# An FFT-mixing block on eight cores: the statistics read by quarters of groups, and two of three channel tiles of the kept pairs mixed ahead

**Profile.** How to read it: one execution, slowest core, us unless ns; L and a number is a source line. 1 busy time by engine, 2 the same in 40 slices (tenths; PEclk the granted TensorE clock), 3 DMA queues, 4 the chain that set the end, 5 groups by cost and what they waited for, 6 DMA issues and landing times.

```text
span 930.2 us, 9965 instructions; the slowest of 8 cores (911.0 to 930.2 us)
## 1 busy us (share of the span) xinstructions
PE 628.4 (68%) x3629; PEld 573.3 (62%) x3629; DVE 801.5 (86%) x939; ACT 409.1 (44%) x698; POOL 72.4 (8%) x83
## 2 busy tenths in 40 slices
PE   0165500000020099998988999999999999999997
PEld 0155400000020088898988999999999999998455
DVE  4688889788978738999999999999999999997883
ACT  0033300000010002546767678688787777765322
POOL 0000000000000000010230120120110101200001
PEclk9975555555555589999999999999999999988887
DMA  8999999999999800055698898898896987797607
GB/s 268 322 325 329 332 323 306 338 342 340 341 339 339 264 1 1 18 88 79 151 180 136 182 230 201 201 231 195 213 232 159 258 205 195 170 222 160 195 1 220
DMA packets 60484, 200.76 MB, mean 216 GB/s; under 512 B 27716, under 2 KB 29844, under 8 KB 41492
## 3 DMA queue, kind: packets, MB, share of 16 engines
q1 hardware_dynamic: 42340, 151.56, 49.8%
q0 software_dynamic: 18096, 48.57, 29.0%
HBM read 149.58 MB, written 25.36 MB: 188 GB/s over the span
## 4 chain that ended last, share of the span: by engine, by line
PE 30%; DMA 28%; DVE 27%; issue 9%; ACT 3%; SPq 1%; POOL 0%; DVEq 0%; ACTq 0%
DMA t_buf<-in_x_all 23%; DVE acc L1284 12%; DVE y L1169 8%; PE ps L748 6%; DMA acc<-tmp 5%; PE ps L802 5%; PE ps L711 4%; PE ps L712 3%; PE ps L713 3%; PE ps L680 3%; DVE tf L1240 2%; DVE acc L1299 1%; PE ps L779 1%; PE ps L783 1%; PE ps L782 1%
## 5 line engine op out<-in xcount | busy, mean ns | idle before, releaser
L1284 DVE SCALAR_TENSOR_TENSOR acc<-t_buf,taps,acc 128x2032 f32<-128x2032 f32 (+5 forms) x216 | 385.7, 1790 | 6.5 <-ACT acc L952 2.8
L1169 DVE BATCH_NORM_STATS2 y<-t_buf 128x6 f32<-128x512 f32 x366 | 224.2, 680 | 61.9 <-DMA t_buf<-in_x_all 56.9
L680 PE MATMUL ps<-dft_s,xt 128*128 128x128 f32 x822 | 132.0, 304 | 156.5 <-DMA xt<-in_x_px 156.5
L680 PEld LDWEIGHTS ps<-dft_s,xt 128*128 128x128 f32 x822 | 128.2, 220 | 163.0 <-DMA xt<-in_x_px 158.0
L711 PE MATMUL ps<-wi_hi,bx_hi 128*128 128x384 f32 x345 | 127.3, 369 | 1.5 <-DVE tf L1240 1.3
L845 ACT ACTIVATE bx_hi<-ps 128x384 fp32r<-128x384 f32 x115 | 56.7, 493 | 162.8 <-PE ps L680 159.6
L712 PE MATMUL ps<-wi_lo,bx_hi 128*128 128x384 f32 x345 | 117.4, 340 | 0.0
L713 PE MATMUL ps<-wi_hi,bx_lo 128*128 128x384 f32 x345 | 117.3, 340 | 0.0
L748 PE MATMUL ps<-dftt_s,tf 128*128 128x128 f32 (+1 forms) x816 | 108.7, 279 | 10.0 <-DVE tf L1240 10.0
L748 PEld LDWEIGHTS ps<-dftt_s,tf 128*128 128x128 f32 x816 | 105.9, 195 | 12.7 <-DVE tf L1240 12.6
L873 ACT ACTIVATE t_buf<-ps,beta 128x512 f32<-128x512 f32 (+1 forms) x102 | 69.7, 684 | 74.5 <-PE ps L748 74.1
(11 more groups left out here) (100 smaller groups left out, 794.5 us busy)
## 6 DMA issues: line engine op xcount, KB each, us to landing
t_buf<-in_x_all SPq DMA_DIRECT2D x88, 1024.0 KB, 16.1
xt<-in_x_px SPq DMA_DIRECT2D x68, 384.0 KB, 7.1
y<-in_x_own POOLq DMA_DIRECT2D x18, 1024.0 KB, 12.1
out<-y SPq DMA_DIRECT2D x18, 1024.0 KB, 7.2
tmp<-tmp POOLq DMA_DIRECT2D x12, 1024.0 KB, 8.2
acc<-tmp POOLq DMA_DIRECT2D x12, 1024.0 KB, 9.6
t_buf<-in_x_all SPq DMA_DIRECT2D x8, 256.0 KB, 14.6
y<-in_x_own POOLq DMA_DIRECT2D x3, 600.0 KB, 15.1
```

The costliest lines, as they stand in the source:

```text
L680: mm = nc.tensor.matmul(dft_bank(n)[:, k * P:(k + 1) * P], xt[:, u % XRING, q, k * P:(k + 1) * P], dft_s[:], start=(k == 0), stop=(k == KT ...
L1169: ins = nc.vector.bn_stats(bnst[:, at:at + 6], ring[:, n % RING, i * BN:(i + 1) * BN])
L1284: nc.vector.scalar_tensor_tensor(dst, src, weight, dst, ALU.mult, ALU.add).then_inc(tap[k], 1)
```

**Old kernel.**

| what | value |
|---|---|
| time, median of 3 runs | 916.41 us (916.3 to 929.61) |
| the profiled execution, slowest core (core 0) | span 930.2 us |
| its core 4 | span 917.3 us, mean granted TensorE clock 0.851 |
| busy share of the span: PE, PEld, DVE, ACT, POOL | 68%, 62%, 86%, 44%, 8% |
| DMA `t_buf<-in_x_all`, share of the chain that ended last | 23% |

**Task.**

```python
# x: (2, 384, 256, 256) f32
def _gn(v, G=32, eps=1e-5):          # mean and variance over 12 channels x the whole image
    g = v.reshape(B_, G, C_ // G, H_, W_)
    m = jnp.mean(g, axis=(2, 3, 4), keepdims=True)
    s = jnp.var(g, axis=(2, 3, 4), keepdims=True)
    return ((g - m) / jnp.sqrt(s + eps)).reshape(v.shape)

def conv(x, fft_filter, w_in, w_dw, w_out):   # P = 8, hid = 384
    t = jnp.einsum('bchw,oc->bohw', x, w_in)
    tp = t.reshape(b, hid, hb, P, wb, P)
    tf = jnp.fft.rfft2(tp, axes=(3, 5)) * fft_filter[None, :, None, :, None, :]
    t = jnp.fft.irfft2(tf, s=(P, P), axes=(3, 5)).reshape(b, hid, h, w)
    t = depthwise_3x3(t, w_dw, padding='SAME')
    x1, x2 = t[:, :hid // 2], t[:, hid // 2:]
    g = jax.nn.gelu(x1, approximate=False) * x2
    return jnp.einsum('bchw,oc->bohw', g, w_out)

x = x + conv(_gn(x), fft_filter, w_in, w_dw, w_out)
```

**Patch.** The image is read in four quarters instead of three channel tiles. A quarter is eight groups of 12 channels over all 128 partitions (16 partitions a group), in 24 chunks of 128 x 1952 floats, and `bn_stats` takes 488 columns. The channels are put in another order: each of the three channel tiles of the product holds one quarter's groups in full (12 rows of every 16) and a third of the channels of a fourth quarter (4 rows of every 16). The quarters are read in the order: own of tile 0, own of tile 1, shared, own of tile 2. After the third, mean and scale of the rows of tiles 0 and 1 are computed from chunk 73 on, between the `bn_stats` of the last quarter; `w_in` is scaled and split for those two tiles, and each of the 24 kept pairs gets the six matmuls of these tiles (`mix_early`). ScalarE stores the sums over the columns of `kept` that were read (`keep_partial`). After the read only tile 2 has its statistics, scale and split left; ScalarE writes each stored sum back to one of five PSUM banks (`seed`) and three matmuls are added (`mix`). `mean_share` is computed tile by tile and added up by VectorE. Three of the forward transforms (pairs 24 to 26) move behind the early mixing.

```diff
-BN = 512
-CHUNK = 2048
+LATE_BANKS = (0, 3, 4, 1, 2)
+PART = CH // 2
+QUARTERS, SHARED, LAST = 4, 2, 3
+SLOTS = GROUPS // QUARTERS
+LANES = P // SLOTS
 LEFT = H * W - STASH * P
-HEAD = LEFT % CHUNK
-SIZES = [HEAD] + LEFT // CHUNK * [CHUNK]
-NCHUNK = len(SIZES)
-IN_PIECES = KT * NCHUNK - 2
+PER_LANE = CPG * LEFT // LANES
+NCHUNK = 24
+CHUNK = PER_LANE // NCHUNK
+BN = 488
+PIECES = CHUNK // BN
+IN_PIECES = QUARTERS * NCHUNK - 2
 RING = 6
-SMALL_FROM, UNITS_FROM, SPLITS_AT = 2, 8, 8
-ENTRIES = 1 + LEFT // BN
-MERGED = 22
+SMALL_FROM, UNITS_FROM, SPLITS_AT, KEPT_AT = 2, 8, 8, 30
+EARLY_AT = (SHARED + 1) * NCHUNK + 1
+ENTRIES = NCHUNK * PIECES
+MERGED = 18
...
+MV_OF_QUARTER = (1, 0, 2, 3)
+def mv_of_kept(k):
+    return LAST + KT - k
+def last_late_pair(bank):
+    return max(n for n in range(STASH) if late_bank_of(n) == bank)
+def late_bank_of(n):
+    return LATE_BANKS[(n + 1) % len(LATE_BANKS)]
...
+        with nc.sbuf_tensor("partials", [P, KEPT, 2, CH], F32) as partials:
             pass
         acc = sb("acc", [P, KT, SR, SIDE])
         g1_hi = sb("g1_hi", [P, SR, SIDE], F32R)
@@ -321,6 +346,8 @@
         g2 = sb("g2", [P, SR, SIDE], F32R)
         y = sb("y", [P, KT, SR, SIDE])
         xt = sb("xt", [P, XRING, UNIT, CH])
+        with nc.sbuf_tensor("ring_partials", [P, 2, BXRING, CH], F32) as ring_partials:
+            pass
...
+        def partial_of(n):
+            if n < KEPT:
+                return [(partials[:, n, :, 0:PART], slice(0, CH))]
+            return [(ring_partials[:, i, n % BXRING, 0:PART], slice(i * PART, (i + 1) * PART)) for i in range(2)]
...
-                    k, c = n // NCHUNK, n % NCHUNK
-                    sp.dma_start(ring[:, n % RING, 0:SIZES[c]], x_all[k, c - 1] if c else x_head[k]
-                                 ).then_inc(chunk_in[n % RING], 16)
+                    sp.dma_start(ring[:, n % RING], x_all[n // NCHUNK, n % NCHUNK]).then_inc(chunk_in[n % RING], 16)
                     continue
-                for i in range(CHUNK // BN):
+                for i in range(PIECES):
                     piece = slice(i * BN, (i + 1) * BN)
-                    sp.dma_start(ring[:, n % RING, piece], x_all[n // NCHUNK, n % NCHUNK - 1, :, piece]
+                    sp.dma_start(ring[:, n % RING, piece], x_all[n // NCHUNK, n % NCHUNK, :, piece]
...
+            def group_sums(bank, of_stream, of_kept):
+                nc.tensor.matmul(ps[:, bank, 0:3], of_lanes, of_stream, start=True, stop=False)
+                nc.tensor.matmul(ps[:, bank, 0:2], of_own, of_kept[0], start=False, stop=False)
                 for k in range(KT):
-                    for c in range(KT):
-                        mm = nc.tensor.matmul(ps[:, bank, k:k + 1], wi[:, c, k * P:(k + 1) * P], gst[:, 11:12],
-                                              start=(c == 0), stop=(c == KT - 1))
+                    mm = nc.tensor.matmul(ps[:, bank, 2:3], of_shared, of_kept[1][k],
+                                          start=False, stop=(k == KT - 1))
                 mm.then_inc(gp, 1)
+            def last_sum(bank, of_stream, of_kept):
+                nc.tensor.matmul(ps[:, bank, 0:1], of_lanes, of_stream, start=True, stop=False)
+                nc.tensor.matmul(ps[:, bank, 0:1], of_own, of_kept, start=False, stop=True).then_inc(gp, 1)
+            def mean_share(c):
+                for k in range(KT):
+                    mm = nc.tensor.matmul(ps[:, 7, c * KT + k:c * KT + k + 1], wi[:, c, k * P:(k + 1) * P],
+                                          shift[:, c:c + 1], start=True, stop=True)
+                mm.then_inc(shared, 1)
...
+                if PRE <= n < PRE + F_BANKS:
+                    pe.wait_ge(tf_ready, last_late_pair(n % F_BANKS) + 1)
...
+            def mix_tile(bank, n, k, first, last):
+                hi = hi_of(n)[:, k * P:(k + 1) * P]
+                lo = lo_of(n)[:, k * P:(k + 1) * P]
+                nc.tensor.matmul(bank, hi, wi_hi[:, k], start=first, stop=False, skip_group_check=True)
+                nc.tensor.matmul(bank, hi, wi_lo[:, k], start=False, stop=False, skip_group_check=True)
+                return nc.tensor.matmul(bank, lo, wi_hi[:, k], start=False, stop=last, skip_group_check=True)
+            def mix_early(n):
+                pe.wait_ge(lo_ready, n + 1)
+                wait(pe, partial_kept, n - M_BANKS + 1)
+                if n == 0:
+                    pe.wait_ge(wi_split, 2 * (KT - 1))
+                for k in range(KT - 1):
+                    mm = mix_tile(mix_bank(n), n, k, k == 0, k == KT - 2)
+                mm.then_inc(partial_done, 1)
             def mix(n):
+                if n < STASH:
+                    pe.wait_ge(seeded, n + 1)
+                    if n == 0:
+                        pe.wait_ge(wi_split, 2 * KT)
+                    mix_tile(late_bank(n), n, KT - 1, False, True).then_inc(a_done, 1)
+                    return
                 pe.wait_ge(lo_ready, n + 1)
-                wait(pe, tf_ready, n - M_BANKS + 1)
+                if n < STASH + M_BANKS:
+                    pe.wait_ge(tf_ready, last_late_pair(F_BANKS + n % M_BANKS) + 1)
+                else:
+                    pe.wait_ge(tf_ready, n - M_BANKS + 1)
                 for k in range(KT):
-                    hi = hi_of(n)[:, k * P:(k + 1) * P]
-                    lo = lo_of(n)[:, k * P:(k + 1) * P]
-                    if n == 0:
-                        pe.wait_ge(wi_split, 2 * (k + 1))
-                    nc.tensor.matmul(mix_bank(n), hi, wi_hi[:, k], start=(k == 0), stop=False)
-                    nc.tensor.matmul(mix_bank(n), hi, wi_lo[:, k], start=False, stop=False)
-                    mm = nc.tensor.matmul(mix_bank(n), lo, wi_hi[:, k], start=False, stop=(k == KT - 1))
+                    mm = mix_tile(mix_bank(n), n, k, k == 0, k == KT - 1)
                 mm.then_inc(a_done, 1)
...
-            for n in range(PRE):
+            for n in range(STASH):
                 forward(n)
                 if n:
                     rest(n - 1)
+            rest(STASH - 1)
+            pe.wait_ge(stat_ready, SHARED + 1)
+            pe.wait_ge(few_made, 8 * KT)
+            group_sums(5, mv[:, 0:3, 0], (mv[:, 5:7, 0], [mv[:, mv_of_kept(k), 0:1] for k in range(KT)]))
+            pe.wait_ge(gs, 8)
+            group_sums(6, spread[:, 0:3], (spread[:, 3:5], [spread[:, 5 + k:6 + k] for k in range(KT)]))
+            for n in range(STASH):
+                mix_early(n)
+            pe.wait_ge(gs, 18)
+            pe.wait_ge(fil_ready, 1)
+            for c in range(KT - 1):
+                mean_share(c)
+            for n in range(STASH, PRE):
+                forward(n)
+                if n > STASH:
+                    rest(n - 1)
             rest(PRE - 1)
-            for n in range(2):
-                group_sum(n, 4 + n)
+            pe.wait_ge(stat_ready, QUARTERS)
+            last_sum(5, mv[:, LAST, 0:1], mv[:, mv_of_kept(KT - 1), 0:1])
+            pe.wait_ge(gs, 22)
+            last_sum(6, spread[:, 0:1], spread[:, 1:2])
             for n in pairs_of(0):
                 through_mixing(n)
-            mean_share(6)
+            pe.wait_ge(gs, 30)
+            mean_share(KT - 1)
...
+            def keep_partial(n):
+                act.wait_ge(partial_done, n + 1)
+                for dst, cols in partial_of(n):
+                    src = mix_bank(n)[:, cols]
+                    if n < KEPT:
+                        src = src.rearrange("p (a c) -> p a c", a=2)
+                    last = nc.scalar.activation(dst, src, ACT.Identity)
+                last.then_inc(partial_kept, 1)
+            def seed(n):
+                act.wait_ge(partial_kept, STASH)
+                act.wait_ge(lo_ready, PRE)
+                if n >= len(LATE_BANKS):
+                    act.wait_ge(tf_ready, n - len(LATE_BANKS) + 1)
+                for src, cols in partial_of(n):
+                    dst = late_bank(n)[:, cols]
+                    if n < KEPT:
+                        dst = dst.rearrange("p (a c) -> p a c", a=2)
+                    last = nc.scalar.activation(dst, src, ACT.Identity)
+                last.then_inc(seeded, 1)
...
-            for n in range(PRE):
+            for n in range(STASH):
                 evacuate_forward(n)
                 if n:
                     evacuate_rest(n - 1)
+            evacuate_rest(STASH - 1)
+            act.wait_ge(gs, 11)
+            nc.scalar.activation(root[:, 0:2], row_spread[:, 0:2], ACT.Sqrt).then_inc(ga, 1)
+            for n in range(STASH):
+                keep_partial(n)
+            for n in range(STASH, PRE):
+                evacuate_forward(n)
+                if n > STASH:
+                    evacuate_rest(n - 1)
             evacuate_rest(PRE - 1)
-            act.wait_ge(gs, 7)
-            nc.scalar.activation(gst[:, 5:6], gst[:, 4:5], ACT.Sqrt).then_inc(ga, 1)
+            for n in range(len(LATE_BANKS)):
+                seed(n)
...
```

(148 more changed lines are left out.)

83 lines of the change are left out of this document (19 added, 64 removed).

**Predicted.** Bounds: DMA late in the read, TensorE from near 320 us to the first depthwise operation, then VectorE. First window 9 to 10 us earlier, 2 to 3 us behind it: 916.4 less about 12.5 us, 904 us (896 to 913).

**Effect.** Change in run time: -1.1%.

| | kernel before | changed kernel |
|---|---|---|
| first set of runs, median | 916.36 us (913.79 to 929.61) | 905.61 us (904.16 to 906.0) |
| ratio, first set | | 0.9888, 95% interval 0.9871 to 0.9906 |
| second set, median | 916.78 us | 904.12 us (ratio 0.9861, 0.9834 to 0.9887) |
| spans of the cores in the profiled execution | 912.2 to 917.9 us (profiled again) | 899.3 to 902.4 us |

The kernel became 10.8 us faster, 1.1%. In some executions the cores of one die or of both show a lower granted clock and take longer: the ratios and the medians under Experiments leave these executions out, the medians of this table hold them, and as the first profile of the kernel before is such an execution, a second one of it ("profiled again") serves for the comparison of all eight cores.

What follows compares the result with a forecast made beforehand.

Steps and rivals of the forecast that it cites:

- the step that the forecast put first: Between the end of the read and the first depthwise window: fewer matmuls there start that window 9 to 10 us earlier.
- the forecast's 60 matmuls at 0.17 us: After the read, ten pairs ahead of the first window lose six matmuls each, 10 us of TensorE.
- the mean's share: Between the read and the first window: of the mean's 1.90 us about 1 us goes.
- The early mixing fits under the read: Before the read ends: 144 matmuls, 25 us or 46 us at the lower clock, end in time on idle TensorE.
- The lower clock at the hand-over: After the read: removed matmuls that ran at the lower clock give back 2 to 3 us more.
- the hand-overs between seed, mixing and filter: Ahead of the first window: poorly hidden hand-overs of three engines, and inverses at the lower clock, cost 3 to 4 us.
- the read would end when it did: In the image read: bound by DMA at 331 GB/s, ending near 320 us, with no gain counted.
- a slower read: Danger in the read: new lengths cut 331 GB/s by 6%, adding 19 us, about 923 us; over 2% slower 0.06.
- the remaining 14 pairs: Behind the first window's start: 84 fewer matmuls, 14 us of TensorE, shorten that part by only 2 to 3 us.

**Why the prediction was right, and which steps of it were not.**

The forecast was 904 us (896 to 913), a gain of 12.4 us and most likely within 2%; 905.61 us were measured, 10.8 us less than the 916.36 us of the kernel before. The main cause is the step that the forecast put first. Two of its terms were wrong, with opposite signs, and inside the first step two more cancelled.

**The main cause: six of nine matmuls of the kept pairs leave the way between the end of the read and the first depthwise window (window 0).** The forecast was that window 0 starts 9 to 10 us earlier. With the early mixing taken out of the changed kernel and all else left, the way is 31.6 us long; with it 21.6 us. The early mixing thus takes 10.0 us off it, which is the forecast's 60 matmuls at 0.17 us, and brings 0.7% of the whole time, about 6.4 us (7 to 9 us by other pairs of runs). The other 1.1 us (32.7 us in the kernel before) agrees with the mean's share, of which only 0.56 us of 1.90 are left on the way (forecast: about 1 us goes), less 0.2 us by which the first matmul now comes later behind the last aggregate (6.74 us instead of 6.54).

**The early mixing fits under the read.** It was forecast to need 25 to 46 us of the last 50 us. Core 4 of the changed kernel shows it from 265.47 to 293.40 us, 28 us, 22 us ahead of the last aggregate at 315.64 us. It did not slow the DMA, which moved 337 GB/s between 272 and 292 us.

**The lower clock at the hand-over was foreseen, but not what it does.** The forecast put a gain of 2 to 3 us on it and a loss of 3 to 4 us on the hand-overs between seed, mixing and filter and on inverses at the lower clock. Neither came at that size. TensorE works without a gap from its first matmul behind the read to the last inverse ahead of window 0, on all eight cores, so the hand-overs cost nothing. And the clock is low for longer, not shorter: 5.6 us behind the first matmul in the mean of the cores, where it had been 4.7 us. On core 4 the first matmuls take 0.32 us each at 0.50 of the clock, since TensorE had been idle from 298 us on; the fourth pair already runs at 0.17 us. On three of the eight cores the clock stays at 0.50 for 8.5 to 9.4 us, the first set of inverses takes 3.5 to 3.9 us instead of 2.8, and the way is 2 to 3 us longer (22.9 to 23.4 us instead of 20.4 to 20.9). The two terms cancelled in the forecast's sum, so the step came out well partly by luck. The Trainium skill, "TensorE: Matmul & The Clock Gate", "What's actually happening", says that a hardware block sets the clock by how busy the array has been recently, with 1.2 and 2.4 GHz as the two states to be seen. The trace of this execution agrees: the granted clock is 0.50 or 1.00, and on core 4 it was 0.50 at 351.82 us, behind idle stretches of TensorE of 3.15 and 5.51 us. A second execution of the changed kernel has 0.81 besides, for about 20 us of the early mixing.

**The step that failed, first: the read would end when it did.** The forecast took the read as bound by DMA over its whole length, from a row of its last 50 us, and named a slower read as the danger. It became faster. In the kernel before, VectorE had 9.6 us of small work in one piece at the end of the first channel tile (two chains that turn the kept pairs' statistics into an entry, and the aggregate of the tile between them). The ring of six chunks ran full, and the image came in at 306 and 302 GB/s between 120 and 160 us instead of 338. When the chains alone were moved away from the tile ends in the kernel before, the rate was 343 and 338 GB/s, the read ended 2.2 us earlier and the kernel took 2.6 us less (ratio 0.9972, 0.9962 to 0.9983). The changed kernel spreads the chains over three chunks and keeps them apart from the aggregates. In the set of runs with that experiment two kernels that are read by quarters ended the read 2.2 and 2.9 us earlier than the kernel before, and the quarter read without the early mixing gained 3.9 us as a whole. In the first set the changed kernel's read ended 5.2 us earlier; whether the rest of that is the change or the set is open.

**The step that failed, second: the remaining 14 pairs would bring 2 to 3 us more behind the first window.** The forecast gave this gain although its own row left VectorE only 1.8 us idle in 40. Instead 2.8 us were lost: from window 0 to the last window it took 538.6 us instead of 535.8, and 2.6 us of this lie between window 0 and window 3 (153.7 us instead of 151.1). The early mixing is what loses them: with the same quarter read and all mixing behind the read the figures were 536.1 and 150.4 us. Part of it is inside window 0. It lasts 33.2 us, 2.4 us more than without the early mixing; what stands there instead is a wait of VectorE of 2.7 us for ScalarE's GELU. ScalarE's timeline on core 4 of the changed kernel shows the way to that wait (start us, us, engine, line, what, and idle time ahead of it):

```profile
353.94 0.70 ACT L995 ACTIVATE t_buf<-ps,beta 128x512 f32<-128x512 f32 x1 [1.56 <-PE ps L827]
355.65 0.70 ACT L995 ACTIVATE t_buf<-ps,beta 128x512 f32<-128x512 f32 x1 [1.00 <-PE ps L827]
356.87 0.71 ACT L995 ACTIVATE t_buf<-ps,beta 128x512 f32<-128x512 f32 x1 [0.52 <-PE ps L827]
357.48 0.48 ACT L976 ACTIVATE ps<-partials 128x384 f32<-128x384 f32 x1
357.98 1.28 ACT L1110 ACT_TABLE_LOAD   x1
359.27 0.48 ACT L1110 ACTIVATE tmp<-acc 64x336 f32<-64x336 f32 x1
359.66 0.56 ACT L976 ACTIVATE ps<-ring_partials 128x192 f32<-128x192 f32 x2
360.17 0.50 ACT L1110 ACTIVATE tmp<-acc 64x384 f32<-64x384 f32 x1
```

Two things stand ahead of the second GELU half that were not there before: the copies into `t_buf` come spaced out, as the 24 inverses take 5.0 us at the lower clock instead of 2.9, and two seeds of 0.48 and 0.56 us stand in ScalarE's queue. What the clock costs is shown by two executions of the changed kernel. On core 4 that set of inverses ran once at 0.50 and once at 1.00: 5.01 and 2.94 us, VectorE's wait 2.73 and 1.17 us, window 0 33.50 and 31.94 us. So 1.56 us of the wait are the clock. The 1.17 us that remain fit the two seeds (1.04 us together), as the kernel without seeds and without the lower clock has no such wait; no run took out the seeds alone. To keep the clock up by added matmuls did not pay: with twelve full matmuls behind each of three pairs the set took 2.84 us, but it began 2.7 us late behind them and the wait was 3.2 us; with six matmuls on zeros the clock fell all the same. TensorE is freed of work here and gets slower by it, at the one place where others wait for it.

The table load of 1.28 us in that queue is named by the Trainium skill, "ScalarE: Activation LUTs", "What ACT_TABLE_LOAD costs", as about 1283 ns with a drain of about 1380 ns beside it. The trace agrees on the load. It shows no such drain: the load starts 0.02 us behind the end of the copy ahead of it, and the activation 0.01 us behind the end of the load. Here the measurement decides.

The rest of the loss is in window 2. It lasts 67.7 us in the changed kernel in the mean of the cores, 66.0 in the kernel before. There VectorE waits 3.3 us instead of 1.8 to 2.0 for ScalarE, and ScalarE 7.0 us instead of 5.5 to 5.7 for the DMA that adds two taps' products into `acc` (core 4). This DMA landed 10.6 to 11.1 us after its issue on all eight cores, where it had taken 8.7 to 9.5 us. In the two kernels with matmuls added to TensorE it took 8.7 to 9.6 us and window 2 lasts only 66 us, though windows 0 and 1 take longer there (87.2 and 88.3 us instead of 86.0). Window 3 is not held at a fixed distance from window 0, however: when the clock stayed up on core 4 and window 0 was 1.56 us shorter, window 3 came 1.5 us earlier too (152.3 us behind window 0 instead of 153.9), and window 2 lasted 67.5 us as before. Why the adding DMA lands later is open; it wasn't tried.

**The sum.** Forecast: 9.5 us on the way, nothing for the read, 3 behind it, 12.5. Read from the profiles, as means over the cores: 11.1 us on the way, 2.2 to 2.9 us from the read in one set and 5.2 us in another, 2.8 us lost behind it, so 10.5 to 13.5 us. The measured times of the slowest core gave 10.8 and 12.7 us in two sets. The total came out well because a gain that was not foreseen met a loss that was not foreseen.

**What to carry to other kernels.**

Moving work of an idle engine under a DMA-bound stretch brings what it takes off the wait that ends last, here ten pairs' matmuls and not the 24 pairs'. Look at a read that is "bound by DMA" slice by slice: one slice with a lower rate can show the place where the consumer let the ring run full, and spreading its side work is then a cheap gain. When an engine's load is cut, look at what it still does on the path: its clock may fall, and the copies that carry the moved results stand in another engine's queue, ahead of work that is waited for. And before an experiment that forces a condition, compare cores and executions of the same program: one of them may already have met it, with nothing added.

**What the runs showed that was not expected.**

TensorE's granted clock fell to 0.50 while it was busy for 3.7 of 5 us and then 4.0 of 5 us with matmuls on 64 rows of zeros among its work, and stayed at 1.00 where full matmuls kept it busy for 5.00 of 5 us. Which of the two, the share or the kind of matmul, makes the difference was not separated.

With all eight cores at work, 384-column matmuls without a gap met two clocks in two executions of the same program. In the one they followed each other every 0.175 us between 272 and 292 us, at a granted clock of 1.00. In the other the clock was 0.81 on all eight cores from about 275 us to 296 us, and they followed each other every 0.197 us. In both, the stretch from 500 to 800 us, with TensorE busy for 97% or more on core 4, ran at 1.00. What sets the 0.81 apart was not tried; it cost nothing here, as the early mixing had 18 us or more to spare.

Where inverses at the lower clock cost time depends on which set is hit. On three cores of one execution of the changed kernel and on four of the other, the set ahead of the one described above took 5.5 us at 0.50, and VectorE did not wait for it.
